# Join stage: the result written over the kept x1, and eight load buffers instead of four

**Profiler page.** The page is one execution under the profiler, slowest core; times in us unless marked ns, Lnnn a source line. Parts: engine busy times, 40 slices in busy tenths (PEclk is TensorE's granted clock), DMA queues, the critical chain, the costliest instruction groups (busy, mean ns, idle before and its releaser), DMA issues. The chain is left out here.

```text
span 802.7 us, 18969 instructions
## 1 busy us (share of the span) xinstructions
PE 684.1 (85%) x4834; PEld 579.1 (72%) x4834; DVE 611.7 (76%) x2191; ACT 564.7 (70%) x1353; POOL 515.7 (64%) x549
## 2 busy tenths in 40 slices
PE   5889999999999989989999998721999999999500
PEld 2777778777778768778778777520999999998400
DVE  3237798898978978979888797542889989988445
ACT  3577887887877868878887886320888888887410
POOL 2233456777757757767777876653477777767654
PEclk9599999999989999999999998555999999999855
DMA  5223232232232222223232234005677777776298
GB/s 186 100 50 89 68 101 68 78 117 78 77 95 83 73 74 97 88 65 105 89 107 66 74 109 98 28 24 141 174 204 199 202 203 203 203 204 187 72 334 293
DMA packets 81198, 98.47 MB, mean 123 GB/s; under 512 B 10305, under 2 KB 60866, under 8 KB 79090
## 3 DMA queue, kind: packets, MB, share of 16 engines
q1 hardware_dynamic: 62258, 72.10, 31.9%
q0 software_dynamic: 8768, 18.24, 6.5%
q10 hardware_dynamic: 10112, 7.49, 2.9%
HBM read 69.93 MB, written 23.66 MB: 117 GB/s over the span
## 5 line engine op out<-in xcount | busy, mean ns | idle before, releaser
L1594 POOL DMA_INDIRECT pair_out<-yb,target x144 | 144.3, 1002 | 60.9 <-issue 45.2
L678 POOL DMA_INDIRECT lists<-ext,pos x128 | 133.5, 1043 | 35.2 <-issue 34.9
L620 POOL TENSOR_TENSOR rstd<-var,neg_half 128x4 f32<-128x4 f32 x47 | 55.1, 1172 | 82.7 <-DVE var L1254 30.0
L88 PE MATMUL bank<-hs_hi,w_up_hi 128*128 128x256 f32 x288 | 88.1, 306 | 0.4
L997 PEld LDWEIGHTS bank<-xc,wts 128*128 128x128 f32 x512 | 66.7, 203 | 22.7 <-issue 20.2
L773 ACT ACTIVATE seg<-csb,cs 128x128 f32<-128x128 f32 x256 | 81.2, 392 | 0.9 <-DMA csb<-cs_rows 0.9
L90 PE MATMUL bank<-hs_hi,w_up_lo 128*128 128x256 f32 x288 | 81.7, 284 | 0.0
L89 PE MATMUL bank<-hs_lo,w_up_hi 128*128 128x256 f32 x288 | 81.6, 283 | 0.0
L88 PE MATMUL bank<-tap_x_hi,h_hi 128*128 128x256 f32 x256 | 80.2, 313 | 0.0
L997 PE MATMUL bank<-xc,wts 128*128 128x64 f32 x512 | 75.5, 294 | 5.4 <-DVE wts L1221 3.7
L1669 PE MATMUL bank<-wo_sb,act_t 128*128 128x128 f32 x576 | 76.8, 276 | 2.4 <-DVE act_t L1713 2.3
(11 more groups left out here) (255 smaller groups left out, 2088.9 us busy)
## 6 DMA issues: line engine op xcount, KB each, us to landing
w1b<-w SPq DMA_DIRECT2D x72, 258.0 KB
csb<-cs_rows SPq DMA_DIRECT2D x16, 1024.0 KB, 4.7
xb<-lists SPq DMA_DIRECT2D x72, 132.0 KB
pair<-pair_out SPq DMA_DIRECT2D x16, 512.0 KB, 5.8
xa<-u SPq DMA_DIRECT2D x16, 256.0 KB
xr<-u SPq DMA_DIRECT2D x16, 256.0 KB
swapped<-bc_t SPq DMA_DIRECT2D x32, 128.0 KB, 2.3
out<-res ACTq DMA_DIRECT2D x16, 256.0 KB, 6.8
```

Of the source, the lines that this page charges most:

```text
L88: pe.matmul(out, left_hi, right_hi, start=start, stop=False)
L620: pool.tensor_tensor(dst[:, :], src[:, :], g.neg_half[:, :], ALU.pow).then_inc(done, 1)
L678: pool.indirect_dma_start(out=g.lists, out_offset=bass.IndirectOffsetOnAxis(ap=pos[q][:, k, c:c + 1], axis=0), in_=ext[:, c, :], in_offset ...
L1594: pool.indirect_dma_start(out=g.pair_out, out_offset=bass.IndirectOffsetOnAxis(ap=target[q][:, s:s + 1], axis=0), in_=yb[q][:, s, :], in_o ...
```

**Timings so far.**

| | us |
|---|---|
| median of three runs | 801.23 |
| lowest and highest | 796.12, 804.8 |
| the profiled execution's own time | 804.61 |
| its span, first to last instruction | 802.7 |
| join stage, from its first issue to the end of the span | 763.2 to 802.7 |

**Reference program.**

```python
x = L0_attn_u                                   # 16 x 512 x 128, f32
h = _layernorm(x) * (1 + ca) + sa
x = x + ga * _L0_attn_ref(h, ...)               # this x is "x1" in the kernel
h = _layernorm(x) * (1 + cb) + sb
x = x + gb * _L0_ffn_ref(h, ...)                # two experts of eight per token
return x

# in _L0_ffn_ref
for e in range(E):
    ...
    out = out + eo * comb[..., e:e + 1]         # comb is nonzero for two e of each token
```

**Change tried.** The tile `res` is gone: VectorE's second operation writes its result over `x1s`, and the store reads from there. Each sequence has a place of its own in `x1s`, so VectorE no longer waits for a store, and one semaphore counts all stores. The load tiles `pair` are eight instead of four, so a load waits for the sum eight sequences back; `ysum` and the PSUM tiles stay at four. The loops are written over the 16 sequences directly, in the same order as before.

```diff
--- before.py
+++ after.py
@@ -1739,74 +1739,64 @@
 
 def join_block(nc, g):
     with ExitStack() as ctx:
-        def deep(name, shape, dt=F32):
-            return [ctx.enter_context(nc.sbuf_tensor(f"{name}{q}", shape, dt)) for q in range(DEEP)]
-
-        def deep_sems(name):
-            return [ctx.enter_context(nc.semaphore(f"{name}{q}")) for q in range(DEEP)]
-
-        pair, ysum, res = deep("pair", [P, NC, 2, D]), deep("ysum", [P, NC, D]), deep("res", [P, NC, D])
-        ps_gate, ps_y = g.psum[0:DEEP], g.psum[DEEP:2 * DEEP]
-
-        pair_loaded, stored = deep_sems("pair_ld"), deep_sems("out_st")
-        gates_ready = ctx.enter_context(nc.semaphore("gates_ready"))
-        summed = ctx.enter_context(nc.semaphore("summed"))
-        gated = ctx.enter_context(nc.semaphore("gated"))
-        joined = ctx.enter_context(nc.semaphore("joined"))
+        def some(n, name, shape, dt=F32):
+            return [ctx.enter_context(nc.sbuf_tensor(f"{name}{q}", shape, dt)) for q in range(n)]
+
+        def sem(name):
+            return ctx.enter_context(nc.semaphore(name))
+
+        AHEAD, NP = 8, 4
+        pair, ysum = some(AHEAD, "pair", [P, NC, 2, D]), some(NP, "ysum", [P, NC, D])
+        ps_gate, ps_y = g.psum[0:NP], g.psum[NP:2 * NP]
+
+        pair_loaded = [sem(f"pair_ld{q}") for q in range(AHEAD)]
+        stored, gates_ready, summed, gated, joined = (
+            sem(n) for n in ("out_st", "gates_ready", "summed", "gated", "joined"))
         block = ctx.enter_context(nc.Block())
-        ROUNDS = NB // DEEP
 
         @block.sync
         def _(sp):
-            for r in range(ROUNDS):
-                for q in range(DEEP):
-                    b = DEEP * r + q
-
-                    wait(sp, summed, b - DEEP + 1)
-                    sp.dma_start(pair[q][:, :, :, :].rearrange("p c k d -> p (c k d)"),
-                                 g.pair_out[2 * b * L:2 * (b + 1) * L, :].rearrange("(p n) d -> p (n d)", p=P))\
-                        .then_inc(pair_loaded[q], 16)
+            for b in range(NB):
+
+                wait(sp, summed, b - AHEAD + 1)
+                sp.dma_start(pair[b % AHEAD][:, :, :, :].rearrange("p c k d -> p (c k d)"),
+                             g.pair_out[2 * b * L:2 * (b + 1) * L, :].rearrange("(p n) d -> p (n d)", p=P))\
+                    .then_inc(pair_loaded[b % AHEAD], 16)
 
         @block.scalar
         def _(act):
-            for r in range(ROUNDS):
-                rows = g.gates2[:, DEEP * r:DEEP * (r + 1), :].rearrange("p b d -> p (b d)")
-                act.activation(ps_gate[r][:, :], rows, ACT.Copy).then_inc(gates_ready, 1)
-            for r in range(ROUNDS):
-                for q in range(DEEP):
-                    b = DEEP * r + q
-                    act.wait_ge(joined, b + 1)
-                    act.dma_start(g.out[b].rearrange("(c p) d -> p c d", p=P), res[q][:, :, :]).then_inc(stored[q], 16)
-            for q in range(DEEP):
-                act.wait_ge(stored[q], 16 * ROUNDS)
+            for n in range(NP):
+                rows = g.gates2[:, n * NB // NP:(n + 1) * NB // NP, :].rearrange("p b d -> p (b d)")
+                act.activation(ps_gate[n][:, :], rows, ACT.Copy).then_inc(gates_ready, 1)
+            for b in range(NB):
+                act.wait_ge(joined, b + 1)
+                act.dma_start(g.out[b].rearrange("(c p) d -> p c d", p=P),
+                              g.x1s[:, b, :].rearrange("p (c d) -> p c d", c=NC)).then_inc(stored, 16)
+            act.wait_ge(stored, 16 * NB)
 
         @block.gpsimd
         def _(pool):
-            for r in range(ROUNDS):
-                for q in range(DEEP):
-                    b = DEEP * r + q
-                    pool.wait_ge(pair_loaded[q], 16 * r + 16)
-
-                    wait(pool, gated, b - DEEP + 1)
-                    pool.tensor_tensor(ysum[q][:, :, :], pair[q][:, :, 0, :], pair[q][:, :, 1, :], ALU.add)\
-                        .then_inc(summed, 1)
+            for b in range(NB):
+                y = pair[b % AHEAD]
+                pool.wait_ge(pair_loaded[b % AHEAD], 16 * (b // AHEAD) + 16)
+
+                wait(pool, gated, b - NP + 1)
+                pool.tensor_tensor(ysum[b % NP][:, :, :], y[:, :, 0, :], y[:, :, 1, :], ALU.add).then_inc(summed, 1)
 
         @block.vector
         def _(dve):
-            for r in range(ROUNDS):
-                for q in range(DEEP):
-                    b = DEEP * r + q
-                    dve.wait_ge(gates_ready, r + 1)
-                    dve.wait_ge(summed, b + 1)
-                    wait(dve, joined, b - DEEP + 1)
-                    yg = ps_y[q][:, :].rearrange("p (c d) -> p c d", c=NC)
-                    gates = ps_gate[r][:, q * D:(q + 1) * D]
-                    dve.tensor_tensor(yg, ysum[q][:, :, :], bc(gates, 1, NC), ALU.mult).then_inc(gated, 1)
-                    dve.wait_ge(gated, b + 1)
-
-                    wait(dve, stored[q], 16 * r)
-                    dve.tensor_tensor(res[q][:, :, :], yg, g.x1s[:, b, :].rearrange("p (c d) -> p c d", c=NC), ALU.add)\
-                        .then_inc(joined, 1)
+            for b in range(NB):
+                dve.wait_ge(gates_ready, b * NP // NB + 1)
+                dve.wait_ge(summed, b + 1)
+                wait(dve, joined, b - NP + 1)
+                yg = ps_y[b % NP][:, :].rearrange("p (c d) -> p c d", c=NC)
+                g0 = b % (NB // NP) * D
+                gates = ps_gate[b * NP // NB][:, g0:g0 + D]
+                dve.tensor_tensor(yg, ysum[b % NP][:, :, :], bc(gates, 1, NC), ALU.mult).then_inc(gated, 1)
+                dve.wait_ge(gated, b + 1)
+
+                x1 = g.x1s[:, b, :].rearrange("p (c d) -> p c d", c=NC)
+                dve.tensor_tensor(x1, yg, x1, ALU.add).then_inc(joined, 1)
 
 
 # ---- launch: one core; the host only lays the inputs out
```

**Estimate beforehand.** DMA engines bound the last stage: from about 764 us, 35.4 us of work plus about 1 us end the span at 798 to 800.5 us. Taking 3.3 us from 801.2 us gives 797.9 us, range 793 to 802 us.

**Outcome.** Run time went down by 0.5%.

| | before | after |
|---|---|---|
| median of 20 runs, us | 803.05 | 799.23 |
| span of the profiled execution, us | 802.7 | 798.6 |
| join stage, first load issued to end of span, us | 39.5 | 36.2 |
| last VectorE operation ends, us into the stage | 36.4 | 28.2 |

The ratio leaves out three slow runs of the kernel after; the medians of all 20 give 0.9952. The time lies inside the range of the prediction.

A forecast was written before the change was run, and what follows sets the result against it.

The forecast's parts named there:

- The main cause: Last stage: VectorE's wait for a store before writing its result goes away, 8.8 us in 6 waits.
- The bytes bound the gain: Last stage: same bytes, 35.4 us of DMA work at share 1.00 to 1.07, span ending 2 to 4.5 us earlier.
- What eight load buffers do: Last stage: filled load queue closes small gaps at 770 to 775 us (share 0.97) and 790 to 795 us (0.93).
- The strongest way to slower: Last stage: loads take DMA from stores; six or more stores drain alone at 166 GB/s, about 9.5 us, near 803 us.
- The size: Whole kernel: 3.3 us less than 801.2 us, giving 797.9 us; chance within 1% 0.85, faster by over 1% 0.12.

**Why the prediction was right, and where its reasons were not.**

**The main cause.** The join stage moves 12.6 MB, 35.4 us of work (share times window) for the 16 DMA engines, both before and after. Before, VectorE waited 8.8 us for stores that still held its result tiles; the results it owed were then worked off at the end, 1.33 us apart, while the DMA engines were at a share of 0.55. Writing over x1 takes that wait away, VectorE is done 8 us before the end of the kernel instead of 3, and the engines stay at a mean share of 0.90 over the last 9 us. The stage went from 39.5 to 36.2 us, and the kernel from 803.05 to 799.23 us (ratio 0.9949). With the forms of the stage run side by side, three times each, the whole change saved 3.4 us, and the result in place with four load buffers 2.6 of them. What carries this is the stage's length in the traces: the times of the whole kernel with four load buffers in place (ratio 0.9991, 0.9959 to 1.0022) scatter too much to show it.

**The bytes bound the gain: right.** The prediction said that the engines must still move the same bytes, took their 35.4 us at a share of 1.00 to 1.07 with about 1 us before and 1 us behind, and expected only the idle part back, 2 to 4.5 us and most likely 3.3, not VectorE's 8.8 us of waiting. Measured after the change: 1.0 us to the first packet, 34.2 us to the last one (a share of 1.04), 1.0 us more to the end. The stage lost 3.3 us in the traces. With half of GpSimd's sum left out (0.72 us instead of 1.26 us a sequence) it took 36.5 us instead of 36.2, so GpSimd doesn't set the end after the change; VectorE is done 8 us before it, and the DMA engines work on.

**What eight load buffers do: the step that was too simple.** The prediction had them close small gaps in the DMA engines' work, as a gain beside the other. The gap at 770 to 775 us did close: a share of 1.03 and 400 GB/s after the change, where four load buffers gave 0.97 and 327 GB/s with the four result tiles and 0.99 and 336 GB/s in the same part of the stage with the result in place. And with the result in place, going from four to eight load buffers took 0.8 us off the stage (38.3 to 37.5 us, run side by side); that the closed gap is all of these isn't shown. The other gap, 0.93 at 790 to 795 us, was misread as one of the load queue: the last packet of a load had passed at 792.8 us, and from 794 to 795 us the stores moved 258 packets where they had moved 676 in the microsecond before, as VectorE handed over too few. It is the result in place that closes that one: with four load buffers and the result in place the share was 1.07 in the same part of the stage. But with eight load buffers alone, the four result tiles kept, the stage took 44.2 us against 40.9, and the kernel as a whole 1.0028 times as long as before the change (1.0000 to 1.0056). A full load queue slows the stores: over 10 us the loads moved 989 packets of 3.6 KB on average and the stores 990 of 0.5 KB, so 256 KB of stores took 5.3 us, and VectorE waited for stores 11.1 us in all, against 8.8 us with four load buffers. The second part of the change pays only because the first has made stores something that nobody waits for before the end. The Trainium skill, "DMA: Bandwidth & Descriptors", section "Queues, rings and completion order", says that each engine takes turns between the queues it has work for, a whole packet at a time. The equal counts agree. Whether an engine changes sides after one packet of the profile's count or after a group of them, the counts can't tell.

**The strongest way to slower: half of it came true.** The prediction feared that the loads would take the engines from the stores, and that six or more stores would drain alone at the end at 166 GB/s. They did pile up: with eight buffers in place the stores also moved 987 packets against 989 of the loads between 773 and 783 us. After VectorE had finished, about 2.1 MB or eight stores were left (344 GB/s to 793 us, 308 to 796 us, 255 to 797.5 us). But they drained at 344 to 255 GB/s. The 166 GB/s were read from a stretch in which VectorE handed over one store in 1.33 us, at most 262144 B / 1.33 us = 197 GB/s; that was the rate of the supplier and not of the queue. In slices of 0.2 us that stretch mostly reads 270 to 300 GB/s while there is a store to move, and next to nothing between two stores. The DMA work of a backlog has to be done at one time or another: with loads and stores run one after the other it came to 36.6 us, about the 35.4 us of the mix.

**The size.** Predicted were 3.3 us less than the 801.2 us of three runs. The 20 runs of each kernel give 3.8 us between medians, and the ratio 2.2 to 6.0 us. The level, 797.9 us, missed 799.23 by 1.3 us; the first three runs alone, with a median of 801.23 us against 803.05 us for the 20, lay 1.8 us low.

**What to carry to other kernels.**

Where the DMA engines bound a stage, add up their own work (share times window) first: what a new order can win is about the stage less that sum, here 4.1 us (3.3 were won), whatever the waits add up to. It is no hard bound, as packets overlap and full stretches read shares of 1.03 to 1.15: here the 35.4 us of work passed in 34.2 us. Then find who lets the engines run dry at the end; a consumer held by a store in the middle shows up as an underfed store queue at the end. Before deepening a load queue, see whether anything waits for the stores beside it: here large load packets against small store packets held the stores to 49 GB/s of 409, and the same eight buffers gave 0.8 us with the result in place and cost 3.3 us without.

**What the hardware showed that was not expected.**

The two queues shared the engines by packets, nearly one to one, while the load queue was full. The kernel after, DMA queues from 773 to 783 us, then from 788 to 796 us, when only stores are left:

```profile
q1 hardware_dynamic: 989, 3.60, 88.1%
q10 hardware_dynamic: 987, 0.50, 16.4%
...
q10 hardware_dynamic: 5336, 2.65, 112.0%
```

Beside a full load queue the stores moved 50 GB/s, alone 331. In the execution that ran the forms of the stage one after the other, the 16 stores with nothing beside them moved only 286 GB/s (from 1350 to 1363 us); what makes the difference is open. In the kernel after, the first store was issued at 768.51 us, and no packet of it shows before 772.2 us: from 768 to 772 us the loads alone moved packets. Why it started so late is open too. The kernel before, with four load buffers, from 775 to 785 us:

```profile
q1 hardware_dynamic: 790, 2.90, 71.4%
q10 hardware_dynamic: 2098, 1.04, 34.7%
```

There the stores moved 2.7 packets for each one of the loads, and got 104 GB/s. Short stretches of the same trace take this mean apart. From 778 to 779 us the loads moved 95 packets and the stores 89, one to one again; from 781.5 to 782.3 us the loads moved 11 and the stores 530, so the load queue had all but run out. That it runs out because only four loads can be issued ahead of the sums fits, but no run shows it by itself.
